# Tower products of a multi-task expert model: where the turned rows are straightened, and the first task's order

**Trace summary.** The page is one execution under the profiler, slowest core; times in us unless marked ns, Lnnn a source line. Parts: engine busy times, 40 slices in busy tenths (PEclk is TensorE's granted clock), DMA queues, the critical chain, the costliest instruction groups (busy, mean ns, idle before and its releaser), DMA issues.

```text
span 1630.8 us, 18755 instructions
## 1 busy us (share of the span) xinstructions
PE 1599.4 (98%) x7040; PEld 1310.5 (80%) x7040; DVE 1340.4 (82%) x1550; ACT 870.3 (53%) x913; POOL 1159.4 (71%) x362
## 2 busy tenths in 40 slices
PE   8999999989999999999999999999999989999998
PEld 6788888867888888888888888888888767777776
DVE  7898888888778879887787798766778898989984
ACT  6566556645555555555545655555555345454542
POOL 5678878997876978887778888677778173635443
PEclk9999999999999999999999999999999999999999
DMA  7888988787767654765776557567657875847510
GB/s 261 258 249 262 349 258 263 255 241 264 235 255 256 227 194 173 260 217 196 259 261 211 198 180 262 203 206 284 237 203 179 196 152 92 164 94 155 104 27 1
DMA packets 114588, 340.10 MB, mean 209 GB/s; under 512 B 9409, under 2 KB 77121, under 8 KB 77633
## 3 DMA queue, kind: packets, MB, share of 16 engines
q1 hardware_dynamic: 111344, 319.23, 60.3%
q0 software_dynamic: 2592, 18.88, 6.0%
q10 hardware_dynamic: 560, 0.79, 0.2%
HBM read 272.77 MB, written 71.34 MB: 211 GB/s over the span
## 4 chain that ended last, share of the span: by engine, by line
PE 82%; DVE 8%; issue 4%; DMA 3%; POOL 2%; ACT 2%; SPq 0%; DVEq 0%; ACTq 0%
PE bank_b L972 15%; PE bank_b L976 15%; PE bank_b L974 15%; PE bank_e L976 8%; PE bank_e L972 8%; PE bank_e L974 8%; PE bank_a L972 4%; PE bank_a L976 4%; PE bank_a L974 4%; DVE gated L1271 3%; DMA raw<-we 2%; POOL right_low L624 1%; DMA blocks<-gated 1%; DVE x_raw L1208 1%; DVE left_low L1213 1%
## 5 line engine op out<-in xcount | busy, mean ns | idle before, releaser
L624 POOL TENSOR_TENSOR right_low<-raw,right_high 128x1024 fp32r<-128x1024 f32 (+1 forms) x263 | 964.6, 3699 | 299.2 <-ACT right_high L715 299.2
L972 PE MATMUL bank_b<-right_high,left_high 128*128 128x512 f32 x1280 | 501.3, 392 | 3.3 <-ACT terms L781 3.2
L715 ACT ACTIVATE right_high<-raw 128x2048 fp32r<-128x2048 f32 (+1 forms) x257 | 437.4, 1718 | 124.8 <-DVE raw L1279 61.8
L976 PE MATMUL bank_b<-right_high,left_low 128*128 128x512 f32 x1280 | 500.7, 391 | 0.0
L974 PE MATMUL bank_b<-right_low,left_high 128*128 128x512 f32 x1280 | 500.4, 391 | 0.0
L972 PEld LDWEIGHTS bank_b<-right_high,left_high 128*128 128x128 f32 x1280 | 240.3, 188 | 56.3 <-ACT terms L781 4.1
L976 PEld LDWEIGHTS bank_b<-right_high,left_low 128*128 128x128 f32 x1280 | 240.3, 188 | 52.7
L974 PEld LDWEIGHTS bank_b<-right_low,left_high 128*128 128x128 f32 x1280 | 240.5, 188 | 52.3
L1271 DVE SCALAR_TENSOR_TENSOR gated<-bank_a,gate,gated 128x512 f32<-128x512 f32 x384 | 257.1, 743 | 6.1 <-ACT bank_a L766 5.3
L972 PE MATMUL bank_e<-right_high,left_high 128*128 128x512 f32 x640 | 250.9, 392 | 2.7 <-issue 2.3
L976 PE MATMUL bank_e<-right_high,left_low 128*128 128x512 f32 x640 | 250.4, 391 | 0.0
(11 more groups left out here) (91 smaller groups left out, 1590.6 us busy)
## 6 DMA issues: line engine op xcount, KB each, us to landing
raw<-spare SPq DMA_DIRECT2D x96, 1024.0 KB, 4.8
raw<-we SPq DMA_DIRECT2D x93, 1024.0 KB, 5.5
blocks<-gated SPq DMA_DIRECT2D x32, 1024.0 KB, 8.7
raw<-blocks SPq DMA_DIRECT2D x80, 256.0 KB, 5.4
spare<-x_raw SPq DMA_DIRECT2D x18, 1024.0 KB, 6.1
gated<-blocks SPq DMA_DIRECT2D x48, 256.0 KB, 6.0
spare<-raw SPq DMA_DIRECT2D x11, 1024.0 KB, 6.4
x_raw<-wt SPq DMA_DIRECT2D x32, 256.0 KB, 8.3
```

The source lines that it names most:

```text
L624: nc.gpsimd.tensor_tensor(right_low[b][:, k, :], slots[slot(m)][:, k, :], right_high[b][:, k, :].bitcast(F32), ALU.subtract).then_inc(low_ ...
L715: nc.scalar.activation(right_high[b][:, k, :], slots[slot(m)][:, k, :], ACT.Copy).then_inc(high_made, 1)
L972: nc.tensor.matmul(to, lhs_high[:, k, :], high_part, start=opens and k == 0, stop=False, skip_group_check=not opens)
L976: last = nc.tensor.matmul(to, lhs_low[:, k, :], high_part, start=False, stop=k == KQ - 1, skip_group_check=not opens)
```

**Old kernel.**

- time, median of 3 runs: 1631.28 us (1630.09 to 1631.63)
- the profiled execution's own time: 1632.62 us
- its span: 1630.8 us
- mean granted clock of PE: 0.997
- busy: PE, DVE, POOL, ACT: 98%, 82%, 71%, 53% of the span
- DMA: 340.10 MB, mean 209 GB/s

**Computes.**

```python
# x 2048x1024, We 8 x 1024 x 1024, Wg 4 x 8 x 1024, Wt1 4 x 512 x 1024, Wt2 4 x 512, all float32
expert_out = relu(einsum('bd,ehd->bhe', x, We))
gate  = softmax(einsum('bd,ted->bet', x, Wg), axis=1)
gated = einsum('bhe,bet->bht', expert_out, gate)
h1    = relu(einsum('bht,tkh->bkt', gated, Wt1))      # the "towers", one for each of 4 tasks
out   = einsum('bkt,tk->bt', h1, Wt2)
```

**Modification.**

1. The high and low parts of tower operands are written in straight order. ACT, POOL and DVE read the turned tile through an access pattern (p, k, a, r) and write the slices one after another, and PE reads a plain run of 512 columns.
2. Tower jobs wait for the piece of the low part that they need, as the experts' do.
3. The low part of quarter 2 goes from DVE to POOL in all four tasks.
4. In the first task alone: the left low part A21 is made ahead of the eight weighings of C12 in the last expert step; the transpose and low part of quarter 3 and the transpose of W21 are earlier in DVE's list; ACT makes quarter 3's high part ahead of those of S1 and S2; SP loads W21 ahead of W22, and W22 only after it.

```diff
+        def loaded(m, k):
+            tile = slots[slot(m)]
+            if m < EXPERT_RIGHTS:
+                return tile[:, k, :]
+            return tile[:, :, :].rearrange("p k n -> p (k n)").rearrange("p (a k r) -> p k a r", k=KQ, r=B)[:, k, :, :]
+
+        def part(tile, m, k):
+            if m < EXPERT_RIGHTS:
+                return tile[m % RING][:, k, :]
+            return tile[m % RING][:, k, :].rearrange("p k (a r) -> p k a r", r=B)
...
-                return (m - EXPERT_RIGHTS) % TOWER_RIGHTS in (2, 3, QUARTERS + W22)
+                return (m - EXPERT_RIGHTS) % TOWER_RIGHTS in (3, QUARTERS + W22)
...
-            seven = [QUARTERS + j for j in ((W11, T1, W22, W21) if t == 0 else (W11, W21))]
+            seven = [QUARTERS + j for j in ((W11, T1, W21, W22) if t == 0 else (W11, W21))]
...
             load_sums_blocks(0, W11)
             load_sums_blocks(0, T1)
-            load_sums_blocks(0, W22)
             for t in range(TASKS):
                 wait_low(sp, tower_right(t, 3))
                 load(tower_right(t, QUARTERS + W21))
+                if t == 0:
+                    load_sums_blocks(0, W22)
...
-                    nc.gpsimd.tensor_tensor(right_low[b][:, k, :], slots[slot(m)][:, k, :],
-                                            right_high[b][:, k, :].bitcast(F32), ALU.subtract).then_inc(low_made, 1)
+                    nc.gpsimd.tensor_tensor(part(right_low, m, k), loaded(m, k), part(right_high, m, k).bitcast(F32),
+                                            ALU.subtract).then_inc(low_made, 1)
...
-                    nc.scalar.activation(right_high[b][:, k, :], slots[slot(m)][:, k, :], ACT.Copy
-                                         ).then_inc(high_made, 1)
+                    nc.scalar.activation(part(right_high, m, k), loaded(m, k), ACT.Copy).then_inc(high_made, 1)
...
+                if t == 0:
+                    right_highs(tower_right(t, 3))
                 left_highs(L, S1)
                 left_highs(L, S2)
-                right_highs(tower_right(t, 3))
+                if t:
+                    right_highs(tower_right(t, 3))
...
-            def product(bank, lhs_high, lhs_low, b, opens, waits=None, turned_rows=False):
-                to = bank[:, :].rearrange("p (a r) -> p a r", r=B) if turned_rows else bank[:, :]
+            def product(bank, lhs_high, lhs_low, b, opens, waits=None):
...
-                    wait_low(pe, m)
                     wait_left_low(pe, CHUNKS + t, j)
                 product(bank, left_high[j][:, :, rows], left_low[j][:, :, rows], m % RING, opens_bank,
-                        turned_rows=True).then_inc(job_done, 1)
+                        pieces_of_right(m) if h == 0 else None).then_inc(job_done, 1)
...
             def first_unit(t):
                 S, L, banks = unit(t, 0), CHUNKS + t, unit_banks(t)
+                if t == 0:
+                    turn(t, 3)
                 left_lows(L, A22)
                 x_sum(L, S1)
                 x_sum(L, S2)
-                tower_lows(t, 2)
+                if t == 0:
+                    tower_lows(t, 3)
                 left_lows(L, S1)
-                turn(t, 3)
+                if t:
+                    turn(t, 3)
                 head(S, C11, 0, banks[C11][0])
                 head(S, C11, 1, banks[C11][1])
-                tower_lows(t, 3)
+                if t:
+                    tower_lows(t, 3)
                 turn(t, QUARTERS + W11)
                 if t == 0:
                     turn(0, QUARTERS + T1)
                 tower_weight_sum(t, T1)
+                if t == 0:
+                    turn(0, QUARTERS + W21)
                 head(S, C21, 0, banks[C21][0])
                 head(S, C21, 1, banks[C21][1])
                 reduce_unit(S, 0, 1, C21)
...
-                if t == 0:
-                    turn(0, QUARTERS + W22)
-                turn(t, QUARTERS + W21)
+                turn(t, QUARTERS + (W21 if t else W22))
...
-                for h in range(2):
-                    weigh(S, C12, h, bank_e[h])
                 if final:
                     left_lows(CHUNKS, A21)
+                for h in range(2):
+                    weigh(S, C12, h, bank_e[h])
```

More of the change, by code:

```diff
@@ L619, in right_lows @@
             def right_lows(m):
-                b, some = m % RING, KQ // pieces(m)
+                some = KQ // pieces(m)
                 for piece in range(pieces(m)):
@@ L699, in right_highs @@
                     return
-                b, some = m % RING, KQ // high_pieces(m)
+                some = KQ // high_pieces(m)
                 if m >= RING:
@@ L970, in product @@
                         waits(k)
-                    high_part, low_part = (of_rows(tile[b], k, turned_rows) for tile in (right_high, right_low))
-                    nc.tensor.matmul(to, lhs_high[:, k, :], high_part,
+                    nc.tensor.matmul(bank[:, :], lhs_high[:, k, :], right_high[b][:, k, :],
                                      start=opens and k == 0, stop=False, skip_group_check=not opens)
-                    nc.tensor.matmul(to, lhs_high[:, k, :], low_part,
+                    nc.tensor.matmul(bank[:, :], lhs_high[:, k, :], right_low[b][:, k, :],
                                      start=False, stop=False, skip_group_check=not opens)
-                    last = nc.tensor.matmul(to, lhs_low[:, k, :], high_part,
+                    last = nc.tensor.matmul(bank[:, :], lhs_low[:, k, :], right_high[b][:, k, :],
                                             start=False, stop=k == KQ - 1, skip_group_check=not opens)
@@ L1097, in first_unit @@
                         m = tower_right(t, o)
-                        if i == 0:
-                            wait_low(pe, m)
                         if o < 2 and h == 0:
@@ L1108, in first_unit @@
                         product(unit_banks(t)[k][h], left_high[left_of(j)][:, :, rows], left_low[left_of(j)][:, :, rows],
-                                m % RING, o in (OF_W11, OF_W12), turned_rows=True).then_inc(job_done, 1)
+                                m % RING, o in (OF_W11, OF_W12), pieces_of_right(m) if i == 0 else None).then_inc(job_done, 1)
             def second_unit(t):
@@ L1298, in tower_lows @@
                 m = tower_right(t, n)
+                k = slice(0, KQ)
                 dve.wait_ge(high_made, high(m, 0))
-                nc.vector.tensor_tensor(right_low[m % RING][:, :, :], slots[slot(m)][:, :, :],
-                                        right_high[m % RING][:, :, :].bitcast(F32), ALU.subtract).then_inc(low_by_dve, 1)
+                nc.vector.tensor_tensor(part(right_low, m, k), loaded(m, k), part(right_high, m, k).bitcast(F32),
+                                        ALU.subtract).then_inc(low_by_dve, 1)
             def unit_sum(S, col):
@@ L1456, in expert_step @@
                     left_lows(c + 1, S3)
+                if final:
+                    left_lows(CHUNKS, A21)
                 for h in range(2):
                     weigh(S, C12, h, bank_e[h])
-                if final:
-                    left_lows(CHUNKS, A21)
                 if edge and c == 0:
```

**After the run.** About level: a run takes 0.47% less time than it did.

1622.69 us median (1620.69 to 1625.83, 8 runs) against 1630.59 us (1627.62 to 1633.07, 8 runs) for the kernel before in the same session: ratio 0.9953, 95% interval 0.9942 to 0.9964, so 7.7 us faster (0.0047 x 1631). The forecast was 13 us. The sign and the range held, the size did not.

A forecast was written before the change was run, and what follows sets the result against it. PE was taken to bound the kernel, by the cost of a matmul and, in the first tower task, by waits. Towers of 326.2 + 11.0 + 1.9 = 339.1 us against 352.1 gave 13.0 less: 1618 us, range 1608 to 1627.

The forecast's parts named there:

- Pitch: All 1440 tower matmuls: 0.2265 us instead of 0.2366 with plain runs, 14.6 us less if PE is fed.
- The price of straightening: ACT, POOL and DVE reading 64 runs of 32 columns for a whole operand: taken to cost nothing.
- the rival on the slow side: POOL's pieces pay for each run: gain gone at 28 ns a run, 1683 us at the far end; chance 0.04.
- the prediction's estimate of 85 ns for each of 32 runs: POOL's pieces: 85 ns a run if each were a small read command of about 102 cycles at 1.2 GHz.
- Turns of DVE and POOL: A DVE sum or subtraction reading two SBUF operands and a POOL piece take turns; the second waits for the whole instruction.
- A21: First task's start: this left low part ends at 1272.7, before PE asks at 1275.0; the 1.7 us stop is gone.
- A22: First task: left low part comes at 1291.2, PE wants it at 1285.9; stop of 5.4 us, 3.0 if DVE first.
- the longer case: First task, PE's 5.4 us stop for A22: should the clock fall afterwards, later waits for POOL swallow its price.
- W21, T1, T2: First task, second pieces of POOL's low parts: PE waits 1.4, 2.6 and 1.5 us.
- From T3 on PE is fed: Rest of the first task: no more waits after T2's jobs end at 1345.8; task ends at 1362.1, before 1366.1.
- Seam and later tasks: Second task's start: PE waits 1.9 us for A21's low part; in later tasks no wait is counted.
- Sum: Towers: 326.2 us of matmuls and waits of 11.0 + 1.9 make 339.1 against 352.1, 13.0 less.

The follow-up runs named there:

- straight: The kernel before with only the straight writing and plain reading of tower operands, nothing moved, reordered or waiting on pieces: 1621.54 us, ratio to before 0.9935.
- low2_on_dve: The changed kernel with quarter 2's low part made by DVE again in all four tasks: 1621.80 us, ratio to before 0.9949.
- combo: The changed kernel with, in the first task, copies of v first, A22 before quarter 3's transpose, C12's heads before T3's sum: 1619.68 us, ratio to before 0.9920.
- copy_v_first: The changed kernel with ACT's two copies of v ahead of the relu of C11 in the first task: 1619.38 us, ratio to before 0.9924.
- pool_sums: combo with the first task's sums S1 and S2 made by POOL instead of DVE: 1616.00 us, ratio to the kernel before 0.9900.

**Why the prediction was right in its range and off in its size.**

- **Pitch**: right. 0.2267 measured for 0.2265, the 14.6 us of the sum were 14.3.
- **The price of straightening**: right, nothing on POOL, ACT or DVE, by `straight`. So the rival on the slow side fell. The Trainium skill (GPSIMD Engine Reference, "Performance pitfalls for Q7 kernels") prices a small read command at about 102 cycles. A run inside one access pattern is not priced so here: the prediction's estimate of 85 ns for each of 32 runs would add 2.7 us to a piece, and the shortest piece is 2363 ns with 32 runs and 2367 with one.
- **Turns of DVE and POOL**: right as a mechanism, and the reason why the moved low part gave nothing (`low2_on_dve`).
- **A21**: right, the stop is gone. **A22**: DVE came first, so the 2.9 us are the 3.0 that the text gave for that case; but the clock fell after them and cost 1.7 us, which the text had tied to the longer case.
- **W21, T1, T2**: the low parts were sized too late. Counted from the first tower matmul, those of W21, T1 and T2 ended 54.0, 62.9 and 68.6 us in, and the forecast's 1326.7, 1334.8 and 1341.8 are 57.1, 65.2 and 72.2. So the 1.4 and 1.5 us at W21 and T2 did not come. T1's stop came, 2.3 for 2.6 us, and what ended it was `head` of C12 on DVE, which the forecast did not have; POOL's low part of T1, which it did have, was as late (`combo`).
- **"From T3 on PE is fed"** is the step that failed. The second unit was followed by low parts alone; the wait for the copies of v was left out. In the trace of before it had just been covered: the first copy ended at 1347.97 and T3 began at 1349.06, as the rows of ACT and PE below this list show. By the forecast's own times PE would have been there at 1345.8, with the copies 1.9 us later than before: a stop of some 4 us that it put at nothing. Measured were 8.4 us and 1.5 at the lower clock.
- **Seam and later tasks**: no wait there. The seam's 1.9 us did not come, as PE was late by then; where T3's stop is taken away, it appears (1.1 us in `copy_v_first`), smaller than predicted.
- **Sum**: 17.4 us of waits for 12.9, and 0.2 less from the pitch. That is the 4.7 us between the towers' 339.1 and 343.8. That the time stayed in the range is in part luck: 9.9 us were left out, and 4.8 of predicted stops (1.4 + 1.5 + 1.9) did not come.

The two rows of the kernel before at T3, of ACT and of PE:

```profile
1347.36 0.61 ACT L781 ACTIVATE terms<-bank_b 128x512 f32<-128x512 f32 x1
```

```profile
1349.06 0.40 PE L972 MATMUL bank_b<-right_high,left_high 128*128 128x512 f32 x1
```

**What to carry to other kernels.**

When a bounding engine gets faster, go through everything it waits for in each job, the releases of its banks and the copies out of them too, and read the cover of each in the old trace. Here a cover of 1.1 us in the first task was gone in the changed kernel, and in the fourth task of `straight` PE met the same copies again. A move in a list that is full is worth what the next release on that list allows, so a reordering should be timed by itself: here it lost 3.4 us inside a change that gained. To see what a move did, compare when each wait ends, counted from a common start, and not how long it is: in `pool_sums` the stops kept their lengths while every release came 2.1 us earlier. Look too at what VectorE does while GpSimd takes over its work: a low part that fell among VectorE's two-operand work gave nothing, and two sums that fell beside its reads of PSUM gave 2 to 3 us, near the limit of what these runs can tell.

**What the runs showed of the hardware that was not expected.**

- PE reads an operand in 4 or 8 runs of 128 or 64 columns at the pitch of one run (0.2267, 0.2266 and 0.2267 us); 16 runs of 32 cost 10 ns a matmul, 32 of 16 cost 16 ns.
- The same idle time can bring the lower clock or not: 2.77 us in the changed kernel and 2.74 in `copy_v_first` were followed by matmuls at 0.43 us, 2.75 us at the same place in `low2_on_dve` was not.
